# Eleven of sixteen key tiles and all expert-weight transposes beside the scores, prologue work on ScalarE and GpSimd

**Profile.** How to read it: one execution, slowest core, us unless ns; L and a number is a source line. 1 busy time by engine, 2 the same in 40 slices (tenths; PEclk the granted TensorE clock), 3 DMA queues, 4 the chain that set the end, 5 groups by cost and what they waited for, 6 DMA issues and landing times.

```text
span 547.3 us, 8941 instructions
## 1 busy us (share of the span) xinstructions
PE 489.4 (89%) x3410; PEld 252.1 (46%) x3410; DVE 321.3 (59%) x703; ACT 446.1 (82%) x553; POOL 54.1 (10%) x53
## 2 busy tenths in 40 slices
PE   1965779799999999999999999998999899999995
PEld 1864222222322232321212222376788788888884
DVE  6787594665724564423232124289976776666665
ACT  1557579689899988999999999986788778787883
POOL 4110300000000006000001300393000000000000
PEclk9989599899999999999999999999999999999999
DMA  7502010000000200000000300011112111211210
GB/s 208 155 15 65 0 21 18 4 11 11 13 11 5 63 12 1 13 5 8 3 7 2 68 1 12 0 30 38 41 56 60 38 44 41 73 53 44 64 52 19
DMA packets 17740, 18.98 MB, mean 35 GB/s; under 512 B 2256, under 2 KB 11392, under 8 KB 17568
## 3 DMA queue, kind: packets, MB, share of 16 engines
q1 hardware_dynamic: 17696, 18.39, 12.3%
HBM read 15.17 MB, written 1.11 MB: 30 GB/s over the span
## 4 chain that ended last, share of the span: by engine, by line
PE 43%; ACT 23%; issue 9%; DVE 5%; POOL 3%; SPq 1%; DMA 0%; ACTq 0%; DVEq 0%
ACT probs L501 20%; PE pv L1091 13%; PE ring L1074 12%; PE pv L1053 8%; PE ring L1036 4%; POOL w_parts L432 2%; PE misc L881 2%; DVE probs L850 2%; ACT h_sb L513 1%; POOL w_parts L430 1%; ACT h_hi L518 1%; SPq L356 1%; PE misc L992 1%; PE misc L971 1%; PE misc L981 1%
## 5 line engine op out<-in xcount | busy, mean ns | idle before, releaser
L501 ACT ACTIVATE probs<-ring 128x1024 f32<-128x1024 f32 (+10 forms) x316 | 270.4, 1011 | 31.1 <-PE ring L1036 30.5
L1053 PE MATMUL pv<-probs,v_op 128*32 128x512 f32 (+11 forms) x1376 | 162.4, 545 | 10.5 <-DVE probs L850 10.0
L1036 PE MATMUL ring<-q_op,k_op 64*128 64x512 bf16 (+11 forms) x688 | 108.2, 353 | 14.3 <-ACT probs L501 7.0
L513 ACT ACTIVATE h_sb<-ring,b1T 128x512 f32<-128x512 f32 x128 | 80.9, 683 | 34.9 <-PE ring L1074 29.5
L875 DVE TENSOR_TENSOR h_lo<-h_sb,h_hi 128x1024 fp32r<-128x1024 f32 x64 | 79.9, 1257 | 37.9 <-ACT h_hi L518 37.9
L850 DVE TENSOR_TENSOR probs<-probs,mask 128x400 f32<-128x400 f32 (+11 forms) x76 | 50.6, 691 | 82.4 <-ACT probs L501 82.1
L1036 PEld LDWEIGHTS ring<-q_op,k_op 64*128 64x128 bf16 x688 | 27.3, 94 | 146.3 <-ACT probs L501 121.3
L1074 PE MATMUL ring<-x_parts,w_parts 128*128 128x512 f32 x384 | 92.5, 390 | 0.0
L1091 PE MATMUL pv<-h_hi,w_parts 128*128 128x512 f32 x248 | 83.6, 398 | 4.8 <-issue 3.3
L1074 PEld LDWEIGHTS ring<-x_parts,w_parts 128*128 128x128 f32 x384 | 71.9, 188 | 15.9 <-issue 1.0
L518 ACT CAST h_hi<-h_sb 128x1024 fp32r<-128x1024 f32 x64 | 67.2, 1051 | 2.0
(11 more groups left out here) (127 smaller groups left out, 331.9 us busy)
## 6 DMA issues: line engine op xcount, KB each, us to landing
gb<-gates_dram SPq DMA_DIRECT2D x32, 256.0 KB, 3.2
raw<-in_L_ffn_w_dram SPq DMA_DIRECT2D x16, 256.0 KB, 2.9
sums<-o_sb SPq DMA_DIRECT2D x128, 16.0 KB
x_sb<-_attn_hidden_states_dram SPq DMA_DIRECT2D x4, 256.0 KB, 4.1
limrow<-limit_dram SPq DMA_DIRECT2D x1, 1024.0 KB, 10.0
out_dram<-x_sb SPq DMA_DIRECT2D x4, 256.0 KB, 2.4
wqkv<-in_L_attn_Wq_dram SPq DMA_DIRECT2D x1, 64.0 KB, 3.5
wqkv<-in_L_attn_Wk_dram SPq DMA_DIRECT2D x1, 64.0 KB, 3.3
```

The costliest lines, as they stand in the source:

```text
L501: nc.scalar.activation(to, of, ACT.Exp).then_inc(ring_drained, 1)
L513: ins = nc.scalar.activation(h_sb[:, m % 2, f, :], ring[:, s % 3, k, :], ACT.Gelu_apprx_tanh, bias=b1T[:, FT * (m % E) + f:FT * (m % E) + ...
L1036: ins = nc.tensor.matmul(to, k_op[rows, 2 * g + c, P * kt:P * kt + P], q_op[rows, u % 2, c, c0:QB], start=True, stop=True, tile_position=( ...
L1053: ins = nc.tensor.matmul(pv[32 * k:32 * k + 32, c0:QB], v_op[:, kt, col:col + 32], probs[:, n % 3, k, c0:QB], start=(kt == 0), stop=(kt == ...
```

**Starting point.**

| what | value |
|---|---|
| median of three runs | 548.46 us (547.23 to 548.69) |
| the profiled execution, its time | 549.15 us |
| its span in the trace | 547.3 us |
| TensorE busy | 489.4 us (89%) |
| ScalarE busy | 446.1 us (82%) |
| VectorE busy | 321.3 us (59%) |
| GpSimd busy | 54.1 us (10%) |
| exponentials, ScalarE, line 501 | 270.4 us, 316 times |
| granted TensorE clock, 0 to 20, 20 to 40, 40 to 60, 60 to 75 us | 1.00, 0.91, 0.86, 0.73 of full speed |

**Task.**

```python
def attn(x, Wq, bq, Wk, Wv, bv, Wo, bo):          # x is layernormed, T = 2048, D = 128, H = 16, hd = 8
    q = (x @ Wq + bq) * hd ** -0.5
    k = x @ Wk
    v = x @ Wv + bv
    scores = jnp.einsum('bqhd,bkhd->bhqk', q, k)
    allowed = (chunk[None, :] <= chunk[:, None]) | (pos[None, :] <= pos[:, None] + 50)   # chunk = pos // 100
    attn = softmax(jnp.where(allowed, scores, neg))
    return jnp.einsum('bhqk,bkhd->bqhd', attn, v).reshape(B, T, D) @ Wo + bo

def ffn(x, gate_w, w1, b1, w2, b2):               # x is layernormed again, E = 8, F = 512
    probs = softmax(jnp.einsum('bsd,ed->bse', x, gate_w))
    topk_probs, topk_idx = top_k(probs, 2)
    y = gelu(x @ w1[topk_idx] + b1[topk_idx]) @ w2[topk_idx] + b2[topk_idx]
    return sum(y * topk_probs)

x = x + attn(layernorm(x)); x = x + ffn(layernorm(x))
```

**Change tried.**

- Only key tiles 0 to 4 are turned in the prologue; tiles 5 to 15 are turned through `misc` beside the scores, the last at step 48. All 16 weight groups go the same way, from step 24 on; before, nine were in the prologue. Their copies out of PSUM move from ScalarE to VectorE.
- The split keys of all four blocks stay in SBUF, in the place that the transposed expert weights take later. The projections use two sets of PSUM banks instead of one; the five key tiles of the prologue go through one bank, before through two.
- ScalarE normalises blocks 1 to 3, which VectorE did, and copies V out of PSUM. GpSimd adds the V bias and makes the three doubled copies of the key parts, which VectorE did. GpSimd's addition of the output bias to x is cut into four, each after a given step.
- The mask table of the first query block is made before the loop, during the all-reduce; the small weights move from step 2 to step 20.
- A branch for very large scores, which these inputs do not take, is changed to fit; it is left out of the diff.

```diff
-EARLY_W = 9
+EARLY_K = 5
...
     at_step(min(LAST_STEP[_u] + LAG, N_STEPS), "o_copy", _u)
 at_step(0, "q_operand", 0)
-at_step(2, "small_weights", 0)
-for _j in range(NB):
+at_step(FIRST_STEP[4], "small_weights", 0)
+for _j in range(1, NB):
     at_step(FIRST_STEP[_j] + 1, "mask_table", _j)
-for _w in range(EARLY_W, W_GROUPS):
-    at_step(FIRST_STEP[2 * NG + 1 + (_w - EARLY_W) // 4] + 5 + (_w - EARLY_W) % 4, "expert_weights", _w)
+for _t in range(EARLY_K, NT):
+    at_step(FIRST_STEP[_t - EARLY_K] if _t < 9 else FIRST_STEP[4 + (_t - 9) // 2] + 1 + 5 * ((_t - 9) % 2), "k_tile", _t)
+for _w in range(W_GROUPS):
+    at_step(FIRST_STEP[4 + _w // 2] + 4 + 4 * (_w % 2) if _w < 8 else FIRST_STEP[6 + _w // 4] + 5 + 2 * (_w % 4),
+            "expert_weights", _w)
...
         y_ps = (N_EXPERT - 1) * [pv[:]] + [ring[:, (SLOT[-1] - 3) % 3, 0, :]]
-        q_ps, k_ps, v_ps = (banks[:, c, :].rearrange("p (i n) -> p i n", i=TB) for c in range(3))
-        kt_bf = [banks[:, 3 + c, :].bitcast(BF16).rearrange("p (c n) -> p c n", c=H // 2) for c in range(2)]
-        wt_ps = [banks[:, 5, :], pv[:]]
+        q_ps, k_ps, v_ps = ([banks[:, 3 * b + c, :].rearrange("p (i n) -> p i n", i=TB) for b in range(2)] for c in range(3))
...
         attnT = sb("attnT", [P, QB], F32)
-        w1T = sb("w1T", [P, E, F], F32)
-        w2T = sb("w2T", [P, E, FT, D], F32)
+        w12 = sb("w12", [P, 2 * E * F], F32)
+        w1T = w12[:, 0:E * F].rearrange("p (e f) -> p e f", e=E)
+        w2T = w12[:, E * F:2 * E * F].rearrange("p (e f d) -> p e f d", e=E, f=FT)
...
+            def v_bias(b):
+                pool.wait_ge(v_copied, b + 1)
+                v_b = v_op[:, TB * b:TB * b + TB, 0:H * VC].rearrange("p i (h c) -> p i h c", c=VC)[:, :, :, 0:HD]
+                nc.gpsimd.tensor_tensor(
+                    v_b, v_b, bias_sb[:, 1, :].rearrange("p (o h d) -> p o h d", o=1, d=HD).to_broadcast([P, TB, H, HD]),
+                    ALU.add).then_inc(v_ready, 1)
+
+            pool.wait_ge(bias_in, 48)
             for b in range(NB):
+                rows = kst[:, b].rearrange("p i h r -> p (i h) r")
                 if b >= 2:
                     pool.wait_ge(summed, b - 1)
-                pool.wait_ge(qv_copied, b + 1)
+                pool.wait_ge(q_copied, b + 1)
                 q_b = q_sb[:, TB * b:TB * b + TB, :]
                 nc.gpsimd.tensor_tensor(sq[:, b % 2, 0], q_b, q_b, ALU.mult).then_inc(q_squared, 1)
+                pool.wait_ge(k_high, b + 1)
+                nc.gpsimd.tensor_copy(rows[:, :, MID0:MID0 + HD], rows[:, :, HI0:HI0 + HD])
+                nc.gpsimd.tensor_copy(rows[:, :, R5:R5 + HD], rows[:, :, HI0:HI0 + HD])
+                pool.wait_ge(k_mid, b + 1)
+                nc.gpsimd.tensor_copy(rows[:, :, MID1:MID1 + HD], rows[:, :, HI1:HI1 + HD]).then_inc(k_doubled, 1)
+                if b < NB - 1:
+                    v_bias(b)
 
             pool.wait_ge(norms_ready, 1)
             nc.gpsimd.partition_all_reduce(nmax[:, 1, :, :].rearrange("p c h -> p (c h)"),
                                            nmax[:, 0, :, :].rearrange("p c h -> p (c h)"),
                                            P, RMAX).then_inc(nmax_ready, 1)
+            v_bias(NB - 1)
 
             pool.wait_ge(flag_ready, 1)
             too_wide = pool.value_load(flag[0:1, 0:1], min_val=0, max_val=1)
             with pool.If(too_wide > 0):
                 nc.gpsimd.iota(key_row, pattern=[[1, T]], base=0, channel_multiplier=0).then_inc(keys_ready, 1)
 
-            pool.wait_ge(xn_ready, NB)
-            pool.wait_ge(bias_in, 48)
-            nc.gpsimd.tensor_tensor(x_sb[:], x_sb[:], bias_sb[:, 2:3, :].to_broadcast([P, NT, D]),
-                                    ALU.add).then_inc(xbo_ready, 1)
+            pool.wait_ge(xn_first, 1)
+            pool.wait_ge(xn_ready, NB - 1)
+            for b in range(NB):
+                pool.wait_ge(pv_done, FIRST_STEP[NG * b + 1] + 2)
+                x_b = x_sb[:, TB * b:TB * b + TB, :]
+                nc.gpsimd.tensor_tensor(x_b, x_b, bias_sb[:, 2:3, :].to_broadcast([P, TB, D]), ALU.add).then_inc(xbo_ready, 1)
...
-            def k_highs(b):
+            def norm_block(b):
+                act.wait_ge(stats_ready, 1)
+                if b >= 2:
+                    act.wait_ge(xn_turned, b - 1)
+                for i in range(TB):
+                    t = TB * b + i
+                    ins = nc.scalar.activation(xn[:, b % 2, i, :], x_sb[:, t, :], ACT.Identity,
+                                               bias=mean_rs[:, t:t + 1], scale=rs[:, 1, t:t + 1])
+                ins.then_inc(xn_ready, 1)
+
+            def kv_block(b):
 
                 act.wait_ge(qkv_done, b + 1)
                 if b >= 2:
                     act.wait_ge(summed, b - 1)
-                    act.wait_ge(k_turned, TB * (b - 1))
-                rows = kst[:, b % 2].rearrange("p i h r -> p (i h) r")
-                nc.scalar.activation(sq[:, b % 2, 1], k_ps, ACT.Square)
-                nc.scalar.copy(rows[:, :, HI0:HI0 + HD], k_ps.rearrange("p i (h d) -> p (i h) d", d=HD)).then_inc(k_high, 1)
-
-            def k_operand(first, last):
-                for t in range(first, last):
-                    act.wait_ge(k_turned, t + 1)
-                    nc.scalar.copy(k_op[:, :, P * t:P * t + P], kt_bf[t % 2]).then_inc(kop_ready, 1)
-
-            def weights(first, last):
-                for w in range(first, last):
-                    act.wait_ge(wt_filled, w + 1)
-                    to = w1T[:, w] if w < E else w2T[:, w - E].rearrange("p f d -> p (f d)")
-                    nc.scalar.copy(to, wt_ps[w % 2]).then_inc(wt_read, 1)
+                rows = kst[:, b].rearrange("p i h r -> p (i h) r")
+                if b == 0:
+                    act.wait_ge(zeros_ready, 1)
+                nc.scalar.activation(sq[:, b % 2, 1], k_ps[b % 2], ACT.Square)
+                nc.scalar.copy(rows[:, :, HI0:HI0 + HD], k_ps[b % 2].rearrange("p i (h d) -> p (i h) d", d=HD)
+                               ).then_inc(k_high, 1)
+                if b == 0:
+                    act.wait_ge(zeros_ready, 2)
+                nc.scalar.copy(v_op[:, TB * b:TB * b + TB, 0:H * VC].rearrange("p i (h c) -> p i h c", c=VC)[:, :, :, 0:HD],
+                               v_ps[b % 2].rearrange("p i (h d) -> p i h d", d=HD)).then_inc(v_copied, 1)
+
+            def k_operand(t):
+                act.wait_ge(k_turned, t + 1)
+                nc.scalar.copy(k_op[:, :, P * t:P * t + P], kt_bf).then_inc(kop_ready, 1)
 
             norm_copy(0)
-            weights(0, 1)
-            k_highs(0)
-            weights(1, 3)
+            norm_block(1)
+            kv_block(0)
             norm_copy(1)
-            weights(3, 4)
-            k_highs(1)
+            norm_block(2)
+            kv_block(1)
             norm_copy(2)
-            weights(4, 5)
-            k_operand(0, 2)
-            k_highs(2)
-            k_operand(2, 4)
+            norm_block(3)
+            k_operand(0)
+            kv_block(2)
             norm_copy(3)
-            k_operand(4, 6)
-            k_highs(3)
-            k_operand(6, 8)
-            weights(5, 6)
-            k_operand(8, 12)
-            weights(6, 7)
-            k_operand(12, 16)
-            weights(7, EARLY_W)
+            k_operand(1)
+            kv_block(3)
+            for t in range(2, EARLY_K):
+                k_operand(t)
...
-            def qv_block(b):
-
-                tiles = slice(TB * b, TB * b + TB)
+            def q_block(b):
+
                 dve.wait_ge(qkv_done, b + 1)
-                nc.vector.scalar_tensor_tensor(out=q_sb[:, tiles, :], in0=q_ps, scalar=SCALE,
+                nc.vector.scalar_tensor_tensor(out=q_sb[:, TB * b:TB * b + TB, :], in0=q_ps[b % 2], scalar=SCALE,
                                                in1=bias_sb[:, 0:1, :].to_broadcast([P, TB, D]),
-                                               op0=ALU.mult, op1=ALU.add)
-                nc.vector.tensor_tensor(
-                    v_op[:, tiles, 0:H * VC].rearrange("p i (h c) -> p i h c", c=VC)[:, :, :, 0:HD],
-                    v_ps.rearrange("p i (h d) -> p i h d", d=HD),
-                    bias_sb[:, 1, :].rearrange("p (o h d) -> p o h d", o=1, d=HD).to_broadcast([P, TB, H, HD]),
-                    ALU.add).then_inc(qv_copied, 1)
+                                               op0=ALU.mult, op1=ALU.add).then_inc(q_copied, 1)
 
             def split_k(b):
 
                 dve.wait_ge(k_high, b + 1)
-                rows = kst[:, b % 2].rearrange("p i h r -> p (i h) r")
+                rows = kst[:, b].rearrange("p i h r -> p (i h) r")
                 left = by_head(rest)
-                nc.vector.tensor_tensor(left, by_head(k_ps), rows[:, :, HI0:HI0 + HD], ALU.subtract).then_inc(k_left, 1)
-                nc.vector.tensor_copy(rows[:, :, MID0:MID0 + HD], rows[:, :, HI0:HI0 + HD])
-                nc.vector.tensor_copy(rows[:, :, R5:R5 + HD], rows[:, :, HI0:HI0 + HD])
```

(160 more changed lines are left out.)

34 lines of the change are left out of this document (16 added, 18 removed).

**Outcome.** Run time went up by 2.1%.

The kernel after takes 559.39 us (median of four, 559.0 to 560.22) against 547.97 us of the kernel before on the same chip: a ratio of 1.0211, 95% interval 1.019 to 1.0231. It is slower by some 11 us, where 543.5 was forecast. Its profiled execution took 559.17 us, with a span of 557.4 us.

What follows compares the result with a forecast made beforehand. The prologue's chain was taken to run through VectorE, and ScalarE's exponentials to pace the scores, with TensorE nearly as full. 548.5 - 9.5 (prologue) + 4.5 (moved work in the scores) = 543.5 us, range 538 to 549.5.

Steps and rivals of the forecast that it cites:

- The prologue, forecast to be 9.5 us shorter: Prologue up to the first scores: first score matmul near 44 us instead of 53.52, so 9.5 us saved.
- The last projection near 33 us: Prologue: with VectorE and ScalarE relieved, the last projection ends near 33 us instead of 37.9.
- The all-reduce 4.5 us behind it: Prologue: the all-reduce of the norms starts some 4.5 us after the last projection instead of 9.1.
- The 6.6 us from the all-reduce to the first score stay: End of the prologue: all-reduce start to first score matmul still takes 6.6 us, so scores start near 44 us.
- the lower clock: Prologue risk, unpriced: TensorE, with fewer transposes to keep it busy, runs at its lower clock and eats into the saving.
- a third of 13 us, 4.5 us: First half of the scores: moved key tiles and weight groups add 13 us of TensorE; a third, 4.5 us, is charged.
- the even charge: Scores: each moved key tile or weight group takes about 0.65 us of TensorE, with a third of the total charged.
- The mask table, worth under 1 us: Scores: the mask table of the first block leaves the loop, worth under 1 us.
- The strongest rival: TensorE limits the scores, all 13 us return; GpSimd holds the all-reduce, prologue only 7 shorter: 554.5 us; slower overall, 0.10.

**Why the prediction was wrong.**

The kernel became slower by a ratio of 1.0211 (559.39 against 547.97 us), where 543.5 us and a range of 538 to 549.5 were forecast. The main cause is in two parts. The prologue, forecast to be 9.5 us shorter, became 4.2 us longer, because GpSimd had work right up to its all-reduce; with that work taken away the first exponential came at 54.13 us (53.95 in the kernel before) and the kernel took 553.86 us (ratio 1.0118). And three units of the score stage that had no slack (a unit is four heads against 512 queries, and there are 16, counted from 0) took in eleven moved pieces, five key tiles and six weight groups, and grew by 8.1 us; with the six weight groups moved on to later units these three gave back 6.5 us, and the kernel took 556.29 us (1.0163). Of the error of the forecast nearly all is the prologue, 13.7 us; for the score stage the forecast was right in total, by terms that cancelled.

**The last projection near 33 us: nearly right.** It ended at 34.2 us, where it had been 37.9 before.

**The all-reduce 4.5 us behind it: wrong, and the largest error.** It came 14.9 us behind: the maxima were ready 10.6 us behind the projection (8.9 in the kernel before), and the all-reduce started 4.3 us behind the maxima (0.14 before). The sum had no term for the first two points below, which lie in between, nor for the third, which delayed the whole prologue.

- GpSimd needed 5.5 us between its last ordinary instruction and the all-reduce (5.47 to 5.78 in all eight traces where it had no longer wait). The kernel before hid that in an idle stretch of 6.37 us; the change filled the stretch with copies, up to 43.6 us, and the all-reduce started at 49.09 though its data were ready at 44.8. With the last block's work taken away from before the all-reduce it started at 44.48, and the kernel took 553.86 us, a ratio of 1.0118 instead of 1.0211. That is nearly half of the loss; 4.0 us of it are in the prologue of its trace, and 1.2 in the last stretch, where the clock did not fall. The Trainium skill, "GPSIMD Engine Reference", section "2.1 Instruction dispatch", says that the first call to a freshly loaded GpSimd kernel pays a code load of about 6 us that has no instruction in the profile; the gaps of 5.47 and 5.52 us here agree with it in size. That code is loaded in them is not shown: the trace of the kernel after has no DMA packet from 36 to 52 us.
- Moving the copies did not relieve VectorE. It was busy for 19.56 of the 20 us from 20 to 40 us, against 17.62 before. It gave up copies and additions, but its own instructions grew while GpSimd worked: a subtraction of 0.69 us took 1.63, a cast of 0.42 took 1.47. With nine of the copies put back on VectorE the kernel took 559.07 us (1.0209), the same, and the maxima came no later (44.3 us against 44.8). The prediction had counted what left VectorE and not what its neighbour does to what stays. The change also put two instructions for the first query operand, 1.7 us on VectorE, ahead of the last block; in the kernel before they ran behind the maxima. No kernel undid that. The Trainium skill, "SBUF — State Buffer", section "Who interferes with whom", says that the two engines share a port pair under an exclusive lock, for VectorE's fast copies and `tensor_scalar` forms and for instructions with two SBUF inputs beside a GpSimd one that reads SBUF; the traces agree.
- The larger memsets of GpSimd now ran at 5.5 to 9 us, over the first normalisation, and held `tensor_scalar` instructions of 0.15 us for 3.4 us. With the three memsets of these two tensors done by VectorE from 1.2 to 5.0 us, mostly before x had arrived, the first block was normalised 2.2 us earlier and the kernel took 556.92 us (1.0164).

**The 6.6 us from the all-reduce to the first score stay: wrong by 1.8 us.** Key tile 5 stands ahead of the first scores in TensorE's order, 1.03 us, and the transposes of the query operand took 1.04 us at the granted clock of 0.50 (1.2 GHz), where they took 0.62 in the kernel before. From 40 to 60 us TensorE was busy for only 4.19 us, where before it had been 11.61 (granted clock 0.86): the transposes had moved away, and the scores began later. The prediction named the lower clock as a risk and gave it no price.

**In the scores, a third of 13 us, 4.5 us: wrong in its make-up.** From the first exponential to the end of the last the stage grew by 4.6 us, which looks like a hit and is luck. It is the sum of +8.1 us in units 5 to 7, +1.1 in units 1 to 4, -3.5 in unit 0 and -1.1 in units 8 to 15. The step at fault is the even charge. A weight group cost nothing in unit 4 (17.57 us with two of them, 17.58 with both moved away), about 0.1 us in unit 8 (22.10 us with four, 21.62 in the kernel before with none) and 1.08 us in units 5 to 7. With the six weight groups moved out of units 5 to 7 these took 46.28 us instead of 52.78. That is more than the 0.66 us that TensorE spends on a group. The groups that then stood in units 10 and 11 cost 0.24 and 0.92 us each there, 4.6 us in all, so that move was worth 1.9 us. Cutting the transposes of a group to a quarter gave back 0.25 us, cutting VectorE's copy to a quarter 0.32, and both cuts 0.57 (four groups in units 6 and 7). The rest, also 0.57, stayed as long as the group stood in the order. It may be the transpose and the copy that were left in the group, 0.33 and 0.29 us, or the hand-over over one bank, with the scores waiting behind it; no run separates them, and no kernel with a second bank was tried.

**The mask table, worth under 1 us: right in kind, but unit 0 lost 3.5 us.** The change also cut GpSimd's 4.51 us addition to x into pieces. In the kernel before it held off three mask multiplications for 5.47 us (0.57 to 0.83 us each in the kernel after). With that piece alone put into the kernel before, unit 0 fell from 12.52 to 8.56 us, but the time stayed at 547.34 against 547.38 us. In its trace some 2.3 us are taken back: 1.2 in units 1 to 15, most of it in unit 2, where a quarter of the addition meets the masks, and 1.1 in the last stretch, at a granted clock of 0.89 from 360 to 375 us. The 1.9 us by which the two traces then differ are not in the medians: the traced execution of the kernel before, 549.15 us, was 1.8 us above the median, and its unit 0 ran at a granted clock of 0.52, against 0.66. How long unit 0 is in a median execution, no trace shows.

**The strongest rival named the right direction and one right cause.** It held that GpSimd would delay the all-reduce, for a prologue still 7 us shorter, and that all 13 us would come back in the scores: 554.5 us. GpSimd did delay it, through its preparation and its hold on VectorE rather than by being slow in its own passes, and the prologue grew by 4.2 us. The scores took back 4.6 us, not 13.

**Left open.** The last stretch, after the exponentials, took 196.0 us instead of 194.8. From 375 to 390 us the granted clock was 0.89 there and 1.00 in the kernel before. Of seven further traces of the changed kernel in variants that leave this stretch alone, three had 194.8 us and 1.00, and four 195.9 to 196.0; the kernel before with its addition cut in four had 195.9. So the 1.2 us come and go with the clock and not with the change; what brings them on was not tried.

**What to carry to other kernels.**

Before giving work to GpSimd, look at what it does next and at what VectorE does meanwhile. The idle time in front of a library instruction such as the all-reduce may be its preparation (5.5 us here), and a moved copy can cost VectorE as much as it saves. Side work for an in-order engine has a price that depends on the stage: compute the waits of the pacing engine unit by unit and put the work where one more piece costs 0.1 us, not where it costs 1.08. Later is not cheap as such: four groups in unit 11 cost 0.92 us each. And when one trace is held against another, look first at how far traces of one and the same stage differ, 2.1 us for the prologue here.

**What the runs showed of the hardware.**

- The way back from the all-reduce costs GpSimd too. A copy followed at once (44.91 us, behind an all-reduce of 44.48), but the first two-input addition came 7.63 us behind the copies; in the kernel after it came 7.72 us behind the all-reduce. Nothing waited for it here.
- A memset of GpSimd does not hold every instruction of VectorE. At 6.47 us in the kernel before, `tensor_tensor` and the statistics ran at 0.14 and 0.28 us beside the memset of qst; in the kernel after `tensor_scalar` stood for 3.4 us beside three memsets back to back, and in one other trace of the same instructions for 1.94 us, until the second of the three had ended.
- The same four-head unit with the same work took 17.57 us at full clock and 19.04 us where the granted clock of the stretch was 0.91, in the kernel with a quarter of the transposes in later units. The kernel before, with nothing moved into that unit, took 17.66 us at 0.90. Unit 0 of the changed kernel took 8.99 us at 0.59 and, with the same work, 7.10 at 0.85.
